# Non-local attention: fp32 theta and phi in 32-row tiles of TensorE, instead of bf16 halves over 128 rows

### Which function is being tuned?

```python
# x: (8, 56, 56, 64); n = 3136 pixels, d = 32
xf = x.reshape(b, n, c)
theta = einsum('bnc,cd->bnd', xf, w_theta) + b_theta
phi   = einsum('bnc,cd->bnd', xf, w_phi) + b_phi
g     = einsum('bnc,cd->bnd', xf, w_g) + b_g
f = softmax(einsum('bnd,bmd->bnm', theta, phi), axis=-1)
y = einsum('bnm,bmd->bnd', f, g)
out = x + (einsum('bnd,do->bno', y, w_out) + b_out)
```

### What was edited?

Theta and phi are kept as fp32, four copies over the 128 rows as the projection leaves them. A score tile is one fp32 matmul over 32 rows; the two tiles of a pair lie at rows 0 and 32. The negated maxima are added by a small bf16 matmul over 3 rows. The maxima pass takes two query tiles at a time, on rows 64 and 96 in the main loop, into two neighbouring banks, and VectorE reduces both with one instruction. ScalarE alone empties a projection, and the splitting on VectorE and GpSimd is gone. A maxima pair stands between the scores and the maxima rows of a unit. The early list has the g projections behind all maxima of chunk 0. The diff, cut:

```diff
-    LOW = 2 * D + 3
     PAIRS = (NK + 1) // 2
     UNITS = QC * PAIRS
     G = 15
+    PIECES = 3
+    LESS = D + PIECES
...
     early = [("T", 0), ("T", 1), ("P", (THETA, 0)), ("P", (PHI, 0))]
     for c in range(1, QC):
-        early += [("T", c + 1)] * (c + 1 < QC) + [("P", (PHI, c))] + [("A", (0, c - 1, t)) for t in range(PER)]
-    early += [("P", (THETA, 1)), ("G", 0)] + [("A", (0, QC - 1, t)) for t in range(PER)] + [("G", 1), ("R", 0)]
+        early += [("T", c + 1)] * (c + 1 < QC) + [("P", (PHI, c))] + [("A", (0, c - 1, t)) for t in range(0, PER, 2)]
+    early += [("A", (0, QC - 1, t)) for t in range(0, PER, 2)] + [("P", (THETA, 1)), ("G", 0), ("G", 1), ("R", 0)]
...
-    ahead, PER_CHUNK = [("A", (c, kc, t)) for c in range(1, QC) for kc in range(QC) for t in range(PER)], QC * PER
+    ahead, PER_CHUNK = [("A", (c, kc, t)) for c in range(1, QC) for kc in range(QC) for t in range(0, PER, 2)], QC * PER // 2
     given = 0
     for n in range(UNITS):
-        upto = min(-(-PER_CHUNK * (n + 5) // PAIRS), given + 3, len(ahead))
-        beside[n] = beside[n] + ahead[given:upto]
+        upto = min(-(-PER_CHUNK * (n + 4) // PAIRS), given + 2, len(ahead))
+        beside[n] = ahead[given:upto] + beside[n]
         given = max(given, upto)
     JOBS = early + [job for jobs in beside for job in jobs]
     AT = {job: n for n, job in enumerate(JOBS)}
-    OWNER = {"T": "act", "P": "dve", "G": "act", "A": "dve", "R": "act", "Y": "dve"}
-    BANK = [(4, 5, 0, 1, 2, 3)[n % 6] if n < len(early) else 4 + (n - len(early)) % 2 for n in range(len(JOBS))]
-    PROJECTED = [m for what, m in JOBS if what == "P"]
-    EARLY_P = sum(what == "P" for what, _ in early)
+    OWNER = {"T": "act", "P": "act", "G": "act", "A": "dve", "R": "act", "Y": "dve"}
+    BANK = [(4, 0, 2)[n % 3] if n < len(early) else 4 if JOBS[n][0] == "A" else 4 + (n - len(early)) % 2 for n in range(len(JOBS))]
+    banks_of = lambda n: (BANK[n], BANK[n] + 1) if n < len(early) or JOBS[n][0] == "A" else (BANK[n],)
+    GROUP = [2 * (n % 2) if n < len(early) else 2 for n in range(len(JOBS))]
...
-        less_high = [sb("theta_less_high", [P, 1]), sb("phi_less_high", [P, 1])]
         x_in = sb("x_in", [P, NT, C])
         xT = sb("xT", [C + 1, N])
 
-        high = [sb("theta_high", [P, N], BF16), sb("phi_high", [P, N], BF16)]
-        low = [sb("theta_low", [LOW, N], BF16), sb("phi_low", [LOW, N], BF16)]
-        h_of, r_of = sb("h_of", [P, 2, NQ], BF16), sb("r_of", [P, 2, NQ])
+        projected = [sb("theta", [P, N]), sb("phi", [P, N])]
+        less, ones_b = sb("less", [LESS, N], BF16), sb("ones_b", [LESS, P], BF16)
...
-        nmax_cols = sb("nmax_cols", [TT, PER, 3], BF16)
+        nmax_cols = sb("nmax_cols", [TT, PER, 2, D], BF16)
...
-                free(BANK[n])
-                on_bank[BANK[n]] = n
+                for b in banks_of(n):
+                    free(b)
+                    on_bank[b] = n
...
-                    pe.wait_ge(high_ready, max(PROJECTED.index((THETA, c)), PROJECTED.index((PHI, kc))) + 1)
-                    q = c * NQ + t * TT
-                    mm = pe.matmul(bank[0:TT, 0:NQ], high[THETA][:, q:q + TT], high[PHI][:, kc * NQ:(kc + 1) * NQ], start=True, stop=True)
+                    pe.wait_ge(act_out, max(emptied(AT["P", (THETA, c)])[1], emptied(AT["P", (PHI, kc)])[1]))
+                    for i in range(2):
+                        r, q = D * (GROUP[n] + i), c * NQ + (t + i) * TT
+                        mm = pe.matmul(ps[0:TT, BANK[n] + i, 0:NQ], projected[THETA][r:r + D, q:q + TT], projected[PHI][r:r + D, kc * NQ:(kc + 1) * NQ], start=True, stop=True)
                 if what == "R":
                     pe.wait_ge(nmax_ready, m + 1)
                     for t in range(PER):
-                        mm = pe.matmul(bank[0:3, t * TT:(t + 1) * TT], nmax_cols[:, t, :], ident_b[0:TT, 0:TT], start=True, stop=True)
+                        mm = pe.matmul(bank[0:LESS, t * TT:(t + 1) * TT], nmax_cols[:, t, :, :].rearrange("q r d -> q (r d)")[:, 0:LESS], ident_b[0:TT, 0:TT], start=True, stop=True)
...
+            def at_of(n, m):
+                return ps[0:KT[m], 2 * (n % 2) + m % 2, 0:NQ]
             def scores(n):
 
                 c, u = n // PAIRS, n % PAIRS
@@ -200,16 +206,23 @@
                 if n >= 2:
                     pe.wait_ge(probs_ready, n - 1)
                 if u == 0:
-                    split = PROJECTED.index((THETA, c)) + 1 if c >= 2 else EARLY_P
-                    pe.wait_ge(lowest_ready, split)
-                    pe.wait_ge(low_h_ready, split)
-                    pe.wait_ge(act_out, emptied(AT["R", c])[1])
+                    pe.wait_ge(act_out, emptied(AT["P", (THETA, c)])[1])
+                if n == 0:
+                    pe.wait_ge(act_out, emptied(AT["P", (PHI, QC - 1)])[1])
                 for m in pair(u):
                     if n < 2:
                         free(2 * (n % 2) + m % 2)
-                    at, keys = ps[0:KT[m], 2 * (n % 2) + m % 2, 0:NQ], slice(m * P, m * P + KT[m])
-                    pe.matmul(at, high[PHI][:, keys], high[THETA][:, cols], start=True, stop=False)
-                    mm = pe.matmul(at, low[PHI][:, keys], low[THETA][:, cols], start=False, stop=True)
+                    r = D * (m % 2)
+                    pe.matmul(at_of(n, m), projected[PHI][r:r + D, m * P:m * P + KT[m]], projected[THETA][r:r + D, cols], start=True, stop=False)
+            def less_maxima(n):
+                c, u = n // PAIRS, n % PAIRS
+                if u == 0:
+                    pe.wait_ge(act_out, emptied(AT["R", c])[1])
+                for m in pair(u):
+                    r = D * (m % 2)
+                    mm = pe.matmul(at_of(n, m), ones_b[r:r + PIECES, 0:KT[m]], less[r:r + PIECES, c * NQ:(c + 1) * NQ], start=False, stop=True)
                 mm.then_inc(score_mm, 1)
...
             scores(0)
+            less_maxima(0)
             at = len(early)
             for n in range(UNITS + 1):
+                jobs = list(range(at, at + len(beside[n])))
+                at += len(jobs)
                 if n + 1 < UNITS:
                     scores(n + 1)
-                jobs = list(range(at, at + len(beside[n])))
-                at += len(jobs)
                 for j in jobs[:1]:
                     side_job(j)
+                if n + 1 < UNITS:
+                    less_maxima(n + 1)
                 if n < UNITS:
                     values(n)
...
-                    p = PROJECTED.index(m)
-                    if p >= 2:
-                        act.wait_ge(dve_out, emptied(AT["P", PROJECTED[p - 2]])[1])
-                    act.activation(h_of[:, p % 2, :], bank[:, 0:NQ], ACT.Copy).then_inc(h_ready, 1)
+                    which, c = m
+                    act.activation(projected[which][:, c * NQ:(c + 1) * NQ], bank[:, 0:NQ], ACT.Copy).then_inc(act_out, 1)
                 if what == "R":
-                    act.activation(low[THETA][2 * D:LOW, m * NQ:(m + 1) * NQ], bank[0:3, 0:NQ], ACT.Copy).then_inc(act_out, 1)
+                    act.activation(less[:, m * NQ:(m + 1) * NQ], bank[0:LESS, 0:NQ], ACT.Copy).then_inc(act_out, 1)
...
-            for which, groups in ((THETA, (0, 0, -1, -1)), (PHI, (0, -1, 0, -1))):
-                for i, v in enumerate(groups):
-                    mine = dve.memset(less_high[which][D * i:D * i + D, :], float(v))
-            mine.then_inc(made, 1)
...
-                if what == "P":
-                    which, c = m
-                    p, cols = PROJECTED.index(m), slice(c * NQ, (c + 1) * NQ)
-                    dve.wait_ge(h_ready, p + 1)
-                    dve.scalar_tensor_tensor(r_of[:, p % 2, :], h_of[:, p % 2, :], less_high[which][:, 0:1], bank[:, 0:NQ], ALU.mult, ALU.add).then_inc(dve_out, 1)
-                    dve.wait_ge(dve_out, emptied(n)[1])
-                    dve.tensor_copy(high[which][:, cols], r_of[:, p % 2, :]).then_inc(high_ready, 1)
-                    dve.wait_ge(high_ready, p + 1)
-                    src, to = (2 * D, D) if which == THETA else (D, 0)
-                    dve.tensor_tensor(low[which][to:to + D, cols], r_of[src:src + D, p % 2, :], high[which][src:src + D, cols], ALU.subtract).then_inc(lowest_ready, 1)
                 if what == "A":
                     c, kc, t = m
                     dve.wait_ge(side_mm, n + 1)
-                    dve.tensor_reduce(part[:, t, kc:kc + 1], bank[0:TT, 0:NQ], AX.X, ALU.max).then_inc(dve_out, 1)
-                    if (kc, t) == (QC - 1, PER - 1):
+                    dve.tensor_reduce(part[:, t:t + 2, kc], ps[0:TT, BANK[n]:BANK[n] + 2, 0:NQ], AX.X, ALU.max).then_inc(dve_out, 1)
+                    if (kc, t) == (QC - 1, PER - 2):
...
-                for n in range(3):
+                for n in range(PIECES):
                     dve.wait_ge(nmax_step, c * STEPS + 2 * n + 1)
-                    ins = dve.tensor_copy(nmax_cols[:, :, n], rest)
-                    if n == 2:
```

(42 more changed lines are left out.)

### What does the profiler show before the change?

The page is one execution under the profiler, slowest core; times in us unless marked ns, Lnnn a source line. Parts: engine busy times, 40 slices in busy tenths (PEclk is TensorE's granted clock), DMA queues, the critical chain, the costliest instruction groups (busy, mean ns, idle before and its releaser), DMA issues. The chain is left out here.

```text
span 944.8 us, 18267 instructions; the slowest of 8 cores (940.5 to 944.8 us)
## 1 busy us (share of the span) xinstructions
PE 723.6 (77%) x7906; PEld 402.8 (43%) x7906; DVE 616.8 (65%) x877; ACT 347.9 (37%) x648; POOL 159.7 (17%) x83
## 2 busy tenths in 40 slices
PE   4899999999988986666674663787885787885277
PEld 2443333333346974555564342432332433333256
DVE  4857666666426649999967366477568377567624
ACT  2233333333445374334230263624623315621112
POOL 5200000000010105433446000004004004003200
PEclk9879999999989989978787776999999899997559
DMA  2200000000000000000000000000000000000001
GB/s 62 67 0 2 0 1 1 1 1 1 1 0 1 2 2 3 2 3 3 3 3 3 1 0 1 1 0 1 1 0 1 1 1 1 1 1 0 1 2 36
DMA packets 14690, 4.99 MB, mean 5 GB/s; under 512 B 13011, under 2 KB 14611, under 8 KB 14611
## 3 DMA queue, kind: packets, MB, share of 16 engines
q1 hardware_dynamic: 13869, 3.73, 1.7%
q10 hardware_dynamic: 742, 0.09, 0.1%
HBM read 3.02 MB, written 0.80 MB: 4 GB/s over the span
## 5 line engine op out<-in xcount | busy, mean ns | idle before, releaser
L339 DVE TENSOR_REDUCE nl_part<-nl_banks 112x1 f32<-112x448 f32 x196 | 116.4, 620 | 54.1 <-PE nl_banks L185 52.6
L294 ACT ACTIVATE nl_probs<-nl_banks 128x896 f32<-128x896 f32 (+1 forms) x91 | 80.8, 888 | 129.3 <-PE nl_banks L212 129.3
L618 PE MATMUL tri_banks<-tri_area,tri_values 128*16 128x56 f32 (+1 forms) x3584 | 68.4, 244 | 59.1 <-DVE tri_area L793 44.4
L793 DVE TENSOR_TENSOR tri_area<-tri_area,tri_v2s 128x1792 f32<-128x1792 f32 x30 | 77.0, 2616 | 23.7 <-ACT tri_area L733 21.8
L618 PEld LDWEIGHTS tri_banks<-tri_area,tri_values 128*16 128x16 f32 (+1 forms) x3584 | 59.2, 110 | 69.5 <-DVE tri_area L793 33.5
L225 PE MATMUL nl_banks<-nl_probs,nl_g 128*33 128x448 f32 (+1 forms) x350 | 86.4, 553 | 0.0
L185 PE MATMUL nl_banks<-nl_phi_high,nl_theta_high 128*112 128x448 bf16 x196 | 71.3, 390 | 12.9 <-DVE nl_part L339 10.4
L793 POOL TENSOR_TENSOR tri_area<-tri_area,tri_v2s 128x1792 f32<-128x1792 f32 x12 | 57.1, 4760 | 91.9 <-PE tri_banks L618 60.9
L1135 PE MATMUL gat_banks<-gat_gather,nodes 128*64 128x98 f32 (+1 forms) x448 | 46.3, 358 | 29.7 <-PEq L440 15.4
L211 PE MATMUL nl_banks<-nl_theta_high,nl_phi_high 128*128 128x448 bf16 (+1 forms) x175 | 62.8, 359 | 1.0 <-ACT nl_theta_low L277 0.9
L212 PE MATMUL nl_banks<-nl_theta_low,nl_phi_low 67*128 67x448 bf16 (+1 forms) x175 | 62.7, 359 | 0.0
(11 more groups left out here) (235 smaller groups left out, 1290.9 us busy)
## 6 DMA issues: line engine op xcount, KB each, us to landing
out_dram<-fft_Y SPq DMA_DIRECT2D x8, 98.0 KB
nl_x_in<-in_x_dram SPq DMA_DIRECT2D x1, 448.0 KB
nl_x_in<-in_x_dram SPq DMA_DIRECT2D x1, 432.0 KB
gat_wvp<-in_graph_wvp_dram SPq DMA_DIRECT2D x2, 192.0 KB
gat_wqk<-in_graph_wqk_dram SPq DMA_DIRECT2D x1, 256.0 KB
fft_tab<-in_dft_dram SPq DMA_DIRECT2D x1, 146.0 KB, 2.1
tri_wo<-in_L_conv_Wo_dram SPq DMA_DIRECT2D x8, 8.0 KB
gat_rows<-in_L_conv_g_dram SPq DMA_DIRECT2D x4, 32.0 KB
```

The costliest lines, as they stand in the source:

```text
L294: act.activation(probs[0:rows, n % 2, 0:m, :], ps[0:rows, at_:at_ + m, 0:NQ], ACT.Exp).then_inc(probs_ready, 1)
L339: dve.tensor_reduce(part[:, t, kc:kc + 1], bank[0:TT, 0:NQ], AX.X, ALU.max).then_inc(dve_out, 1)
L618: mm = pe.matmul(ps[32 * g:32 * g + m, 2 + 2 * (p % 2) + ii // 7, (ii % 7) * W:(ii % 7 + 1) * W], v1s[s][:, GR * ii + g, q, :], wv_[:, buf ...
L793: return engine.tensor_tensor(wv_[:, buf, :, :, :], e, v, ALU.mult)
```

### What were the times without the change?

| what | value |
| --- | --- |
| time, median of three runs | 948.5 us (948.4, 948.5, 950.08) |
| span of the profiled execution, slowest core | 944.8 us (all cores 940.5 to 944.8) |
| busy PE / PE weight loads | 723.6 us (77%) / 402.8 us |
| busy DVE / ACT / POOL | 616.8 us / 347.9 us / 159.7 us |
| non-local stage, about | 0 to 270 us of the span |
| L339 reductions, 196 | 116.4 us |
| L225 values matmuls, 350 records | 86.4 us |
| L211 and L212 score matmuls, 175 each | 62.8 and 62.7 us |
| L185 maxima matmuls, 196 | 71.3 us |
| L294 exponentials, 91 | 80.8 us |

### Did it help?

The kernel now needs 6.3% more time.

The kernel after takes 1011.29 us (median; 1006.62 to 1019.59), the kernel before 949.29 us on the same chip. The ratio is 1.063, with a 95% interval of 1.0598 to 1.0662: slower by about 62 us, where 4.5 us were forecast. The time lies outside the forecast range. Some executions of any kernel here run in a slower state, with the cores of a die at a lower clock, and the ratios leave them out (977.23 us before, 1019.59 us after).

The account below looks back on a forecast made before the run. TensorE was to pace the early stretch, and the one-buffer loop of maxima pairs most of the main loop. 948.5 us, minus 6 early, plus 10.5 in the main loop (227 us), gave 953 us, range 930 to 975.

Parts of the forecast that it names:

- TensorE's granted clock was already 0.99 there: Main loop: the granted clock was taken as already 0.99, with no clock term in the sum.
- 4 us for the projections, outputs and copies that interrupt the loop: Main loop: side jobs that interrupt it were priced at 4 us in all, within the 227 us forecast.
- A maxima pair, its reduction and the hand-over make a loop of 2.25 us; a unit without one takes 2.1 us: Main loop: one shared maxima buffer makes its steps sequential, 84 pairs at 2.25 us, plus 16 units at 2.1 us.
- The terms given for the loop (0.95, 1.09 and 0.14 us): Main loop, each maxima pair: matmuls 0.95 us, reduction 1.09 us, hand-over back 0.14 us, put near 2.25 us together.
- Row tiles run together: Main loop scores: two 32-row fp32 tiles overlap, priced like the values matmuls at 0.95 us for four passes.
- times over 1000 us for tiles that do not overlap: Whole kernel: if row tiles did not overlap at all, far slower, over 1000 us; given little chance.
- Its case for the other side: Main loop: four row tiles overlap at 0.75 us, weight loads hide; loop about 208 us, kernel 934; faster given 0.40.
- The early stretch saves 6 us: Early stretch: splitting gone, TensorE sets near 3.3 us a chunk instead of 3.91; six chunks and earlier maxima save about 6 us.
- The rest of the kernel is untouched: Stages after the non-local one: they keep their code, so the sum has no term for them.

### Why was the prediction wrong?

The main cause of the measured slowdown is TensorE's clock, which the forecast took as given. The kernel after ran 72.6 us of its main loop at 1.2 GHz on the slowest core, the kernel before 2.5 us, and in the early stretch five of eight cores stayed at that level up to 73 to 96 us, where before all left it at 23 to 25 us, until their g projections. A straight line through the eight cores' main loops against their time at 1.2 GHz gives 238 us without any and 0.37 us for each us of it, so 27 us of the main loop; by a core that rose early (main loop begun at 51.7 instead of 62.4 us) it is about 11 us of the early stretch. Together that is an estimated 38 us of the 60 between the two spans. Point by point:

- **"TensorE's granted clock was already 0.99 there", so the sum has no term for the clock.** This is the step that failed. The sentence took a level measured on full-array bf16 matmuls and carried it to 32-row tiles. When the kernel before was left as it was and only its 196 maxima matmuls contracted 32 rows instead of 128, it took 1098.25 us, 1.158 times its time, and its cores first rose to 2.4 GHz at 142 to 386 us. When in the kernel after only the early maxima pairs went back to full-array bf16, all cores rose at 20 to 23 us and the kernel took 993.15 us, 18 us less, of which at most about 4 us are the cheaper early matmuls themselves. When all maxima went back to full-array bf16 and the scores stayed on 32 rows, no core that had left the low stretch of its g projections fell back in the main loop, though one of them was at 1.2 GHz up to 180 us. The Trainium skill, "TensorE: Matmul & The Clock Gate", section "The HAM clock gate", says that TensorE's clock is gated to half unless recent activity lifts the gate. The trace agrees with the two levels. It also shows that the busy time of a profile does not tell the level: from 30 to 35 us TensorE was busy 4.76 of 5 us in the kernel after and stayed at 1.2 GHz, and busy 3.51 of 5 us in the kernel before and stayed at 2.4.

- **"4 us for the projections, outputs and copies that interrupt the loop."** This term was too small by about 14 us. At full clock the loop would take 238 us by the line through the cores. The 84 pairs at 2.24 us and 16 units at 2.02 us account for 220, which leaves 18 us. Every side job now shares one buffer with the maxima pairs, which is the likely reason; of its parts only the chunk ends were tried. At a chunk's end three pairs follow one another, and the step between two full exponentials takes 7.7 us at full clock where it took 4.3 before; the loop has five such ends. With one pair of each fourteen left out the step fell to 5.9 us, no core had a low stretch from 124 us to the end of the main loop, and the kernel took 977.79 us.

- **A maxima pair, its reduction and the hand-over make a loop of 2.25 us; a unit without one takes 2.1 us.** Both right: 2.24 and 2.02 us at full clock, and the loop was the pace of most units. The terms given for the loop (0.95, 1.09 and 0.14 us) add up to 2.18; measured, the reduction begins 1.05 us after the matmuls, takes 1.09, and 0.10 goes by to the next pair.

- **Row tiles run together.** Right, and better than priced: early, two pairs on four row groups took 1.13 us where one pair alone takes 1.01. The forecast kept times over 1000 us for tiles that do not overlap; they did overlap, and the time came out there by the clock. Its case for the other side is added up wrongly: 84 x 2.03, 16 x 1.75 and 4 us make 202.5 us and a kernel of 928.5 us, not 208 and 934. The Trainium skill, "TensorEngine Tiling (Array Packing)", section "Key Properties", says that tiles run independently and that a change of tiling mode drains the engine. The trace agrees with the first by the 1.13 us. It fits the second: a filler over all rows between two pairs made four records at 1.2 GHz last as long, 1.84 us, as eight without it. But a matmul that takes all rows would part the two pairs without a drain too, so no run here shows the drain by itself.

- **The early stretch saves 6 us.** The mechanism was right: VectorE no longer set the pace, and a core at full clock took 3.24 us a chunk (3.3 forecast, 3.91 before) and began its main loop 3.8 us sooner than the kernel before. At 1.2 GHz it was 4.85 us, and the stretch lost 6.9 us on the slowest core.

- **The rest of the kernel is untouched.** Right: 677.4 and 677.6 us from the last full exponential to the end.

The forecast was 4.5 us slower, the two spans differ by 60.0; of the 55.5 us that the sum lacks, the clock is 38 us, the interruptions about 14 us and the early saving about 2 us. Slower was thought a little more likely than not, and the slower loop of maxima pairs was the reason; at full clock the kernel would still have been some 22 us slower, so the direction had its ground and the size did not. Not settled: whether the clock falls because fewer rows are in work or because each change of the row count leaves the array idle for a moment. Fillers over 128 and over 32 rows (ratios 1.083 and 1.079 to before, with overlapping intervals) did not tell these apart, and full-row fillers did not bring the early rise. The kernel with full-array maxima beside 32-row scores changes its row count more often and kept the clock once it was up, which speaks against the changes alone; but TensorE also stood idle less in its step at a chunk's end (0.41 us of 6.60, against 0.71 of 7.73).

### What carries over to other kernels?

Before trading full-array bf16 matmuls for row-tiled ones, price the new matmuls at both clock levels, because equal streaming time is no promise of an equal clock; ask which stretches would then consist of little else. Read the level from the duration of a matmul that the change does not touch, not from the busy share and not from the granted clock ahead of its first record. When two alternating buffers become one, count the turns of the loop where work bunches (here the ends of chunks), not only the average unit.

### What did the runs show of the hardware?

- The low clock held for a long time while TensorE was busy nearly all the time: with 32-row maxima matmuls in the kernel before, one core stayed at 1.2 GHz up to 386 us, TensorE being busy 273.3 of 275 us. With full-array maxima beside 32-row scores one core stayed there up to 180 us, busy 120.0 of 120 us from 60 us on.
- Cores of one execution differ in when they first rise, with the same program: 27 to 96 us in the kernel after, 142 to 386 us in the kernel before with 32-row maxima. The slowest core sets the time, so the spread is paid as well.
- Four 32-row fp32 tiles of 448 columns took 1.13 us together at full clock, two took 1.01 us.
